# Mask and maximum in one VectorE operation a head, instead of mask products on TensorE

### What does this kernel compute?

```python
def attention(q, k, v, W_proj, b_proj):          # q = layernorm(x), k = v = ctx
    # q, k, v are split into 16 heads of 16
    scores = einsum('bhqd,bhkd->bhqk', qh, kh) * 1/sqrt(16)
    scores = where(abs(key - query) > 64, -inf, scores)
    y = einsum('bhqk,bhkd->bhqd', softmax(scores), vh)
    return y @ W_proj.T + b_proj

def experts(x, Wg, W1, W3, W2):                  # top 2 of 8 for each token
    top_v, top_i = top_k(x @ Wg, 2)
    y[e] = (silu(x @ W1[e]) * (x @ W3[e])) @ W2[e]
    return sum over the two of softmax(top_v) * y[top_i]

x = x + attention(layernorm(x), ctx, ctx, W_proj, b_proj)
x = x + experts(layernorm(x), Wg, W1, W3, W2)
```

### What was edited?

VectorE adds the bf16 mask to each head's scores and takes that head's maximum in one operation a head. This operation writes the negated masked scores to SBUF (a new buffer of two sides) and their minimum, which is the negated maximum, to neg_max. The exponential reads that buffer with a scale of -1. The mask products on TensorE are gone, so each score product starts and ends its own group, and TensorE waits for the maxima of n-2 rather than for the exponentials. VectorE waits for the exponentials of n-2 before it writes the buffer.

```diff
--- before.py
+++ after.py
@@ -110,6 +110,7 @@
         kT = [sb(f"kT{u}", [P, NPAIR, T], F32R) for u in range(2)]
         qT = [sb(f"qT{u}", [P, NPAIR, T], F32R) for u in range(2)]
         neg_max = [sb(f"neg_max{g}", [P, 4], F32) for g in range(2)]
+        masked = [sb(f"masked{g}", [P, 4, SPAN], F32) for g in range(2)]
         probs = [sb(f"probs{g}", [P, 2, 3, 2, WIN], F32) for g in range(2)]
         probs_T = [sb(f"probs_T{g}", [P, 6, P], F32) for g in range(4)]
         sums = [sb(f"sums{g}", [P, H], F32) for g in range(2)]
@@ -642,8 +643,8 @@
                         h = 2 * (2 * (s % 4) + r) + par
                         ins = act.activation(
                             probs[g][:, r, :, par, :],
-                            ps_s[:, g, par, SPAN * r:SPAN * r + SPAN].rearrange("p (j c) -> p j c", j=3),
-                            ACT.Exp, bias=neg_max[g][:, 2 * par + r:2 * par + r + 1],
+                            masked[g][:, 2 * par + r, :].rearrange("p (j c) -> p j c", j=3),
+                            ACT.Exp, scale=-1.0, bias=neg_max[g][:, 2 * par + r:2 * par + r + 1],
                             accum_out=sums[w][:, h:h + 1])
                 ins.then_inc(S["exp_done"], 1)
 
@@ -795,11 +796,18 @@
                         .then_inc(S["v_bd_done"], 1)
 
             def maxes(i, s):
-                g, n = s % 2, i * SPT + s
+                g, n, q = s % 2, i * SPT + s, (s // 4) % 2
                 dve.wait_ge(S["scores_done"], times(n + 1))
-                dve.tensor_reduce(neg_max[g][:, :].rearrange("p (e r) -> p e r", e=2),
-                                  ps_s[:, g, :, 0:2 * SPAN].rearrange("p e (r c) -> p e r c", r=2),
-                                  AX.X, ALU.max, negate=True).then_inc(S["max_done"], 1)
+                dve.wait_ge(S["exp_done"], times(n - 1))
+                dve.nop().then_inc(S["dve_waited"], 1)
+                for par in range(2):
+                    for r in range(2):
+                        h = 2 * par + r
+                        ins = dve.tensor_tensor_reduce(
+                            out=masked[g][:, h, :], in0=ps_s[:, g, par, SPAN * r:SPAN * r + SPAN],
+                            in1=mask[:, q, :], scale=-1.0, scalar=3e38, op0=ALU.add, op1=ALU.min,
+                            accum_out=neg_max[g][:, h:h + 1])
+                ins.then_inc(S["max_done"], 1)
 
             def probs_turned(i, s):
 
@@ -1125,21 +1133,18 @@
             def scores(i, s):
                 n, g, u, q = i * SPT + s, s % 2, s // 8, (s // 4) % 2
                 b = i * 2 + u
-                pe.wait_ge(S["exp_done"], times(n - 1))
+                pe.wait_ge(S["max_done"], times(n - 1))
                 if s % 8 == 0:
                     parts_copied(b, 6)
                 if s % 8 == 4:
                     parts_copied(b, 8)
-                for par in range(2):
-                    pe.matmul(ps_s[:, g, par, 0:2 * SPAN], ident_bf[:, :],
-                              mask[:, q, :].unsqueeze(1).broadcast_to([P, 2, SPAN]), start=True, stop=False)
                 for r in range(2):
                     pair = 2 * (s % 4) + r
                     for par in range(2):
                         rows = slice(64 * par, 64 * par + 64)
                         ins = pe.matmul(ps_s[:, g, par, SPAN * r:SPAN * r + SPAN],
                                         qT[u][rows, pair, P * q:P * q + P],
-                                        kT[u][rows, pair, WIN * q:WIN * q + SPAN], start=False, stop=(r == 1))
+                                        kT[u][rows, pair, WIN * q:WIN * q + SPAN], start=True, stop=True)
                 ins.then_inc(S["scores_done"], 1)
 
             def prob_transposes(i, s):
```

### Where does the old version spend its time?

How to read it: one execution, slowest core, us unless ns; L and a number is a source line. 1 busy time by engine, 2 the same in 40 slices (tenths; PEclk the granted TensorE clock), 3 DMA queues, 4 the chain that set the end, 5 groups by cost and what they waited for, 6 DMA issues and landing times.

```text
span 662.0 us, 17235 instructions
## 1 busy us (share of the span) xinstructions
PE 587.0 (89%) x4026; PEld 472.7 (71%) x4027; DVE 366.5 (55%) x754; ACT 345.6 (52%) x902; POOL 293.6 (44%) x325
## 2 busy tenths in 40 slices
PE   4899999999999612899999999979999979999980
PEld 4577777777776511788888888858888858888870
DVE  5787788778777488353354453372344363343351
ACT  3688778878878600443547372543544623334340
POOL 6344344334330172473466675373465472333322
PEclk9799999999999855989999999998999979999995
DMA  6612222221201005061163544134163111221112
GB/s 218 174 58 66 71 79 71 72 79 54 73 24 42 30 8 195 26 211 31 24 214 77 169 151 103 32 106 126 22 214 48 16 24 24 32 32 22 26 16 24
DMA packets 38951, 51.08 MB, mean 77 GB/s; under 512 B 5553, under 2 KB 33586, under 8 KB 38930
## 3 DMA queue, kind: packets, MB, share of 16 engines
q1 hardware_dynamic: 31442, 40.46, 19.4%
q0 software_dynamic: 7488, 10.39, 9.4%
HBM read 41.19 MB, written 9.64 MB: 77 GB/s over the span
## 4 chain that ended last, share of the span: by engine, by line
PE 83%; DVE 8%; issue 4%; DMA 1%; ACT 1%; POOL 1%; DVEq 1%; POOLq 0%; ACTq 0%
PE ps L1311 32%; PE ps L1325 10%; PE ps L1153 8%; PE ps L1327 5%; PE ps L1369 5%; PE ps L1115 5%; PE ps L1170 3%; PE ps L1140 3%; PE ps L1134 3%; PE ps L1195 3%; PE ps L1184 2%; PE ps L1288 1%; DMA out_dram<-y_out,add_row 1%; PE ps L1193 1%; PE ps L1278 1%
## 5 line engine op out<-in xcount | busy, mean ns | idle before, releaser
L1311 PE MATMUL ps<-wts,xT 128*128 x896 | 220.4, 403 | 4.8 <-issue 2.8
L1311 PEld LDWEIGHTS ps<-wts,xT 128*128 128x128 f32 x896 | 170.1, 193 | 40.4 <-issue 5.9
L1080 DVE TENSOR_TENSOR hidden<-ps,gated 128x512 f32<-128x512 f32 x78 | 53.1, 690 | 111.8 <-PE ps L1311 75.9
L1325 PE MATMUL ps<-wts,hT 128*128 x298 | 109.9, 409 | 4.3 <-DVE hT L1095 4.3
L643 ACT ACTIVATE probs<-ps,neg_max 128x192 f32<-128x192 f32 x256 | 104.5, 430 | 12.9 <-DVE neg_max L800 12.6
L520 POOL TENSOR_TENSOR wts<-raw,wts 128x2048 f32 (+1 forms) x17 | 85.5, 5033 | 23.8 <-ACT wts L687 15.7
L1327 PE MATMUL ps<-wts,hT 128*128 x298 | 83.6, 281 | 0.0
L571 POOL DMA_INDIRECT out_dram<-y_out,add_row x39 | 62.0, 1590 | 36.4 <-POOL add_row L568 36.4
L731 ACT ACTIVATE gated<-ps 128x512 f32<-128x512 f32 x78 | 45.9, 597 | 56.8 <-PE ps L1311 55.8
L1325 PEld LDWEIGHTS ps<-wts,hT 128*128 128x128 f32 x298 | 56.1, 188 | 16.9 <-issue 5.2
L800 DVE TENSOR_REDUCE neg_max<-ps 128x4 f32<-128x768 f32 x64 | 60.9, 951 | 9.6 <-PE ps L1140 8.9
(11 more groups left out here) (164 smaller groups left out, 863.6 us busy)
## 6 DMA issues: line engine op xcount, KB each, us to landing
raw<-in_L_ffn_W_dram SPq DMA_DIRECT2D x24, 1024.0 KB, 5.2
v_in<-in_ctx_dram SPq DMA_DIRECT2D x16, 256.0 KB, 3.8
k_in<-in_ctx_dram SPq DMA_DIRECT2D x16, 128.0 KB, 2.1
x_in<-in_x_dram SPq DMA_DIRECT2D x16, 128.0 KB, 2.1
x_res<-in_x_dram SPq DMA_DIRECT2D x16, 128.0 KB, 2.1
out_dram<-x SPq DMA_DIRECT2D x16, 128.0 KB, 1.7
xn_rows_dram<-xn SPq DMA_DIRECT2D x16, 128.0 KB, 1.8
xg<-xn_rows_dram,gather_row POOLq DMA_INDIRECT x39, 2.9
```

Source lines behind the costliest of these rows:

```text
L1080: dve.tensor_tensor(hidden[:, HALF * a:HALF * a + HALF], ps_h[:, 1, a, :], gated[:, HALF * a:HALF * a + HALF], ALU.mult).then_inc(S["hidde ...
L1311: ins = pe.matmul(ps_h[:, m, a, :], xT[n][:, x_part, c, :], w[:, part, c, HALF * a:HALF * a + HALF], start=first or not whole, stop=last)
L1325: pe.matmul(ps_out[:, :], hT[n][:, 0, c, :], w[:, c, :, :].rearrange("p a n -> p (a n)"), start=(c == cs[0]), stop=False)
```

### What were the times without the change?

| what | us |
|---|---|
| time before, median of 3 runs | 663.62 (661.02 to 664.05) |
| the profiled execution | 663.74 |
| its span in the profile | 662.0 |
| TensorE matmul busy (PE) | 587.0 (89%) |
| VectorE busy (DVE) | 366.5 (55%) |
| ScalarE busy (ACT) | 345.6 (52%) |
| GpSimd busy (POOL) | 293.6 (44%) |
| chain that ended last: PE / DVE | 83% / 8% |

### What was expected?

TensorE bounds attention before; VectorE was to take over at 3.35 to 3.7 us a step against 3.28, idle included. 64 steps at +0.07 to +0.4 us, middle about +14 us, gave 677 us, range 655 to 702.

### Did it help?

Change in run time: +1.2%.

The changed kernel takes 670.33 us (median of 4 runs, 668.58 to 671.25) against 662.44 us (4 runs, 661.02 to 664.05) for the kernel before: ratio 1.0115, 95% interval 1.0078 to 1.0153. It is slower by about 7.9 us. The profiled execution took 668.58 us, span 666.8 us; that of before 663.74 us, span 662.0 us.

The account below looks back on a forecast made before the run.

Parts of the forecast that it names:

- the two terms of the sum: Attention stage, per step: 0.48 us removed from TensorE, and 0.6 to 0.9 us more than before for VectorE.
- TensorE's relief: Attention stage: two mask products a step leave TensorE, 31.0 us in all, 0.48 us a step, on the path.
- VectorE's four operations: Attention stage: four operations of some 360 ns plus 20 to 100 ns for fetches, 1.5 to 1.8 us against 0.95.
- the way to the other side: Attention stage: fetch hidden, four operations 1.3 us, VectorE 3.0 us a step, about 650 us; faster by over 0.5% 0.22.
- TensorE's place as the bound: Attention stage: VectorE needs 3.25 to 3.55 us a step and becomes the bound, 3 to 4% idle.
- The exponential's new source: Attention stage: the exponential's changed source touches ScalarE, which does not bind; no cost given.
- The forecast of +14 us: Attention stage: 64 steps at +0.07 to +0.4 us each, with about +14 us as the middle.
- the expert stage is untouched: Expert stage: the change does not affect it; no time added or removed.

### Why the time came out inside the forecast, and by other terms than the forecast's

The prediction was 677 us, slower, in a range of 655 to 702; measured were 670.33 us. Direction and range held. Of its sum, both terms were too large (what TensorE is relieved of, and above all what VectorE gets on top), and a cost of its own was missing. That the direction held is in good part luck: the missing cost made the loss, and the two terms of the sum alone would have come out about even.

**The main cause of the net loss is the reload of VectorE's code at each turn of its attention loop, which the prediction did not have.** The attention loop runs four passes, and a turn is the jump back from the end of a pass. The change makes VectorE's loop 434 instructions long instead of 304. In the kernel after, 3.0 us then pass from the branch to the next instruction (0.3 before), VectorE stands for 2.2 to 2.3 us of them without a releaser at each of the three turns, and 16 packets of instructions come in between 60 and 220 us, where the kernel before has 1 and no gap at its turns. With VectorE's loop written out as straight code the changed kernel takes 660.99 us instead of 670.33, and the kernel before, written out in the same way, 661.41 instead of 663.63. Relative to the kernel before of the same runs these are steps of 1.4% and 0.4%; the difference is 1%, about 7 us. With 130 instructions that are never executed put into the loop of the kernel before, the gap (3.42 us) and the loading (15 packets) appear there as well, and the attention stage grows by 7.6 us; the branch round these instructions may have a part in that. How much of the 7 us is the reload is less certain than that it is there, because writing out also removes the branches inside the passes. In a kernel without mask products (the mask left out of the computation), whose loop is short and brings in no code but whose TensorE is not full, writing out saved 3.8 us by the ratios and 4.6 us of attention stage in the traces. Measured against that kernel the reload is 6 us by the ratios and 5 us by the traces; against the kernel before it is 7 and 8 us. So it made some 5 to 8 us of the loss of 7.9 us, and in the middle most of it. The other kernels agree in kind. VectorE's program of 1,389 instructions, the attention stage in one straight stretch of it, ran without such gaps (0.74 us at most from 60 to 200 us), and the loop that ends 504 instructions into VectorE's program stalls at its turn (2.27 us) where the one that ends at 374 does not. How code is fetched, and what sets the two loops apart besides their length, no run shows.

**TensorE's relief was over-sized.** The prediction took the 31.0 us of the mask products' row, 0.48 us a step. Matmul rows overlap their neighbours here, by 0.07 to 0.17 us. In the kernel before (preparation of queries, mask products, score products):

```profile
84.80 0.60 PE L1115 MATMUL ps<-ident,q_parts 128*128 128x128 f32 x4
85.23 0.49 PE L1134 MATMUL ps<-mask,ident_bf 128*128 128x384 bf16 x2
85.65 0.46 PE L1140 MATMUL ps<-kT,qT 64*128 64x192 f32 x4
```

and in the kernel after:

```profile
84.68 0.60 PE L1123 MATMUL ps<-ident,q_parts 128*128 128x128 f32 x4
85.21 0.47 PE L1145 MATMUL ps<-kT,qT 64*128 64x192 f32 x4
```

The pair of mask products is 0.49 us long, but the next product starts 0.42 us after its start, and when the pair is gone the group before it stretches by 0.1 us to the next start (0.43 to 0.53). TensorE's busy time over the whole kernel fell by 18.8 us, 0.29 us a step, not by 31.0. And not all of that was to be had: the kernel before without mask products took 653.42 us, 10.2 us less than 663.63, and in the written-out form 12.4 us less by the medians, 10.3 by the ratios. There VectorE and ScalarE are at 84% and 86%, and the engines wait for each other in their queues.

**VectorE's four operations were over-sized too.** The prediction put 360 ns on each and 20 to 100 ns on top for the fetch of the maximum, 1.5 to 1.8 us a step against 0.95. The lengths were right (351 ns, and a second instruction of 81 ns), but neither is what the queue pays: the operations start 0.28 us apart and the fetch is hidden in the next one, so the four take 1.1 us from the first start to the next instruction, and the single reduction took 0.86 us by the same measure. That is 0.25 us a step, 16 us in all, instead of the forecast 0.6 to 0.9 us a step. That starts follow each other closer than lengths say stood in the trace of before: the reduction is 0.95 us long there.

The prediction named the way to the other side: the fetch is hidden and the four operations take only 1.3 us, and then TensorE's relief shows as 0.2 us a step, about 650 us. Its condition came true, by more than it asked. The 650 us did not come even with the turns gone (660.99 us), so that way had something wrong besides. Waits between the engines and ScalarE's longer exponentials (both below) are what the traces offer; they were not tried apart.

**VectorE did not take TensorE's place as the bound.** It is busy 33.2 of 40 us in the kernel after, not the 96 to 97% that the prediction left it. With the mask products put back on TensorE in the written-out kernel after, the time rises from 660.99 to 666.72 us. If VectorE alone paced the steps, this would have been free. If TensorE alone paced them, the mask products would have cost what they cost beside the short VectorE work, 12.4 us by the medians and 10.3 by the ratios. They cost 5.7 and 5.3. TensorE needs VectorE's copy of the transposed probabilities for its next ones, and its wait for it grew from 2.2 to 16.9 us. The four operations ahead of that copy in VectorE's queue are not the whole reason. Written out, the kernel after has 9.0 us of this wait, so the turns go with about half of it; without mask products and with the one short reduction it is 8.3 us in loop form and 5.1 written out; and with the mask products put back beside the four operations it is 2.1 us. That fits a TensorE that arrives early once it is relieved; which queue then makes it wait was not tried apart.

**The exponential's new source was said not to matter.** The exponentials of a step start 0.40 us apart from PSUM and 0.44 us apart from SBUF in the traces, 0.16 us a step on ScalarE. Four operations, new source and changed waits together cost 12.0 us by the medians (660.99 against 648.95 us) and 10.9 by the ratios; how this splits between VectorE and ScalarE was not measured and stays open. Nor was the other part of the change tried alone, that TensorE waits for the maxima of n-2 and VectorE for the exponentials.

So the change comes out as two terms that cancel within what the runs can tell, 10 to 12 us of relief against 11 to 12 us of work on VectorE and ScalarE, and some 5 to 8 us for the turns on top. The forecast of +14 us had no turns in it and overcharged VectorE.

The reading that the expert stage is untouched held: 423.7 us from the start of the routing to the end, against 423.9.

### What carries over to other kernels?

Count the instructions that a change puts into a hardware loop, not only their time. A gap that ends with "issue" right behind the loop's branch in every pass, together with packets on the instruction queue in the middle of the loop, was here code being loaded, and straight code took it away. Neither sign is enough alone: the kernel before has a gap of 1.06 us with "issue" ahead of the residual in three passes and no such loading, and the written-out kernel after has 7 packets between 60 and 220 us and none of the gaps of 2.2 to 2.3 us at the places of the turns. Price an operation by the distance from its start to the next start in its queue, and the removal of one by no more than the fall of the engine's whole busy time, since lengths of neighbouring rows overlapped here, on VectorE by 0.07 us and on TensorE by 0.07 to 0.17 us. Work moved from a full engine (99%) to one at 80% that waits for it in turn was worth little here: 19 us off the one and 16 us onto the other came out about even. And when a control asks what an edit gives by itself, take one that is loaded like the changed kernel: writing the loop out gave 2 us where TensorE was full and 4 us where it was not.

### What did the runs show of the hardware?

- At a turn of a VectorE loop of 434 instructions 3.0 us passed from the branch to the next instruction, 2.2 to 2.3 us of it with VectorE idle, and 16 packets of code came in over 160 us. With a body of 304 instructions it was 0.3 us and 1 packet.
- A maximum handed out by VectorE's combined operation was fetched by an instruction of its own, 81 ns long (as the exponential's sum is on ScalarE, 216 ns in the kernel before), and this was hidden where more work followed: four operations over 192 elements from PSUM, 0.35 us long, start 0.28 us apart, and the overlap of 0.07 us is what a copy of 0.41 us without a fetch shows to its next (0.33 us from start to start).
- The exponential over 192 elements with its sum goes from 0.40 to 0.44 us from start to start when it reads SBUF, with a scale of -1, instead of PSUM; the two were not tried apart.
- Of two conversions of 128x2048 elements on VectorE and GpSimd that started 0.07 us apart, the one that started first took 2.29 us (VectorE) or 4.60 us (GpSimd) and the other 6.70 us (GpSimd) or 6.67 us (VectorE), so that it ended 4.5 or 2.1 us after the first, about its own length. What makes one lengthen the other no run shows. In the kernel with the instructions that are never executed six of the seven VectorE conversions came second instead of two, and its time behind the attention stage was 21 us longer; TensorE's waits explain 13 us of that, and what changed the order was not found.
